# Causal similarities from stacked rounded and low pieces instead of fp32 products

**Profiler page.** One profiled execution on the slowest core, in us unless ns is written; L12 is line 12 of the kernel. 1 busy time (PEld: TensorE's weight loads), 2 busy tenths in 40 slices (PEclk: granted clock), 3 DMA queues, 4 the chain that ended last, 5 costly groups with the idle time before them and its releaser, 6 DMA issues. The chain is left out here.

```text
span 807.4 us, 14505 instructions; the slowest of 8 cores (799.9 to 807.4 us)
## 1 busy us (share of the span) xinstructions
PE 766.3 (95%) x4208; PEld 536.7 (66%) x4208; DVE 699.0 (87%) x2018; ACT 656.9 (81%) x1348; POOL 601.7 (75%) x697
## 2 busy tenths in 40 slices
PE   7778889999999999999999999999999999998886
PEld 6737556767676767666767676767676767676565
DVE  6786799999999999999999999999999997755546
ACT  6532789999999999899999999989899999975540
POOL 1542599898888898978888889898989898863410
PEclk9998899999999999999999999999999999999989
DMA  8200000020002000200020002000200000000000
GB/s 234 89 1 1 1 1 0 1 106 1 2 1 106 1 1 2 105 2 1 2 105 1 1 1 105 1 1 2 105 2 0 1 1 2 1 1 1 1 1 14
DMA packets 4520, 20.23 MB, mean 25 GB/s; under 512 B 2207, under 2 KB 2790, under 8 KB 3386
## 3 DMA queue, kind: packets, MB, share of 16 engines
q1 hardware_dynamic: 4442, 19.30, 6.8%
HBM read 19.04 MB, written 0.26 MB: 24 GB/s over the span
## 5 line engine op out<-in xcount | busy, mean ns | idle before, releaser
L982 POOL TENSOR_TENSOR k_wlow<-k_w,k_whigh 128x512 fp32r<-128x512 f32 x384 | 495.6, 1315 | 77.2 <-ACT k_whigh L1271 77.2
L1461 DVE SCALAR_TENSOR_TENSOR k_w<-bank,k_ew 128x512 f32<-128x512 f32 x512 | 346.0, 680 | 27.8 <-PE bank L1068 12.3
L1267 ACT ACTIVATE k_ew<-bank 128x512 f32<-128x512 f32 x512 | 302.8, 603 | 14.0 <-PE bank L1037 12.8
L1271 ACT ACTIVATE k_whigh<-k_w 128x512 fp32r<-128x512 f32 x384 | 244.7, 637 | 35.9 <-DVE k_w L1461 34.1
L1060 PE MATMUL bank<-k_whigh,k_thigh 128*128 128x512 f32 x384 | 215.9, 562 | 2.9 <-ACT k_kvs L1283 2.9
L1037 PE MATMUL bank<-k_pieces,k_sel 128*128 128x512 f16 x512 | 197.0, 386 | 3.9 <-DVE k_w L1461 3.5
L1068 PE MATMUL bank<-k_wlow,k_thigh 128*128 128x512 f32 x384 | 154.8, 403 | 0.0
L1065 PE MATMUL bank<-k_whigh,k_tlow 128*128 128x512 f32 x384 | 154.1, 401 | 0.0
L1063 PE MATMUL bank<-k_w,k_table 128*128 128x512 f32 x256 | 133.5, 603 | 0.0
L1037 PEld LDWEIGHTS bank<-k_pieces,k_sel 128*128 128x128 f16 x512 | 53.7, 105 | 85.2 <-issue 49.0
L1060 PEld LDWEIGHTS bank<-k_whigh,k_thigh 128*128 128x128 f32 x384 | 74.7, 195 | 25.3 <-issue 16.7
(11 more groups left out here) (303 smaller groups left out, 1123.5 us busy)
## 6 DMA issues: line engine op xcount, KB each, us to landing
k_table<-in_table SPq DMA_DIRECT2D x8, 2048.0 KB, 8.5
k_sel<-in_pair_sel SPq DMA_DIRECT2D x1, 512.0 KB
wtab<-in_w_tables SPq DMA_DIRECT2D x1, 288.0 KB, 3.1
bxcx<-in_ssm_bc SPq DMA_DIRECT2D x1, 256.0 KB, 3.9
wk<-in_wq_pk_keys SPq DMA_DIRECT2D x1, 256.0 KB, 5.3
out<-h SPq DMA_DIRECT2D x2, 128.0 KB, 2.0
e_w<-in_w SPq DMA_DIRECT2D x1, 130.0 KB
wq<-in_wq SPq DMA_DIRECT2D x1, 128.0 KB
```

Of the source, the lines that this page charges most:

```text
L982: G.tensor_tensor(wlow[:, r, :], wt[:, r, :], whigh[:, r, :].bitcast(F32), ALU.subtract).then_inc(s["wlow"], 1)
L1267: A.activation(ew[:, g % 4, :], Z[g % 4][:], ACT.Exp).then_inc(s["exp"], 1)
L1271: A.activation(whigh[:, g % RING, :], wt[:, g % RING, :], ACT.Copy).then_inc(s["whigh"], 1)
L1461: V.scalar_tensor_tensor(wt[:, g % RING, :], Z[g % 4][:], -SHIFT, ew[:, g % 4, :], ALU.is_ge, ALU.mult).then_inc(s["weight"], 1)
```

**Starting point.**

| what | value |
|---|---|
| median of 3 timed runs | 807.44 us (807.29 to 818.65) |
| the profiled execution: time, span | 809.16 us, 807.4 us |
| spans of the 8 cores | 799.9 to 807.4 us |
| PE busy | 766.3 us (95%) |
| DVE busy | 699.0 us (87%) |
| ACT busy | 656.9 us (81%) |
| POOL busy | 601.7 us (75%), of it `k_wlow` 495.6 us, 1315 ns each |

**Computes.**

```
scores, idx = top 16 of 64 x 64 product keys for each token    # two half keys, their sums
w = softmax(scores)                                            # over the 16 chosen
k = sum of w * keys_table[idx];  v = sum of w * values_table[idx]     # 4096 rows of each head
q = x @ Wq                                                     # 64 wide
sim = (q @ k.T) * 64 ** -0.5, masked causally, then softmax over the keys
out += (softmax @ v) @ Wo
```

**Modification.** The query is no longer copied once for two heads on 128 rows. For each head of a pair ACT writes a scaled copy in fp32r on rows 0 to 63 of `q2`, and DVE writes what the rounding left on rows 64 to 127. The scaled keys go to `kf` in fp32; ACT rounds them to `khigh`, POOL copies `khigh` to its own lower 64 rows, and DVE writes the difference to `klow`, whose lower rows stay zero. A similarity is then one pass with `khigh` and one with `klow`, each as wide as the causal part, where it was an fp32 product on the 128 rows. The mask's product stands between the two. The attention's steps all move two tiles later.

```diff
-    ATT = [dict(sim=9 + 4 * it, peak=10 + 4 * it, exp=12 + 4 * it, turn=13 + 4 * it, copy=14 + 4 * it, out=15 + 4 * it,
-                add=16 + 4 * it) for it in range(TT)]
+    ATT = [dict(sim=11 + 4 * it, peak=12 + 4 * it, exp=14 + 4 * it, turn=15 + 4 * it, copy=16 + 4 * it, out=17 + 4 * it,
+                add=18 + 4 * it) for it in range(TT)]
-        ks = sb("ks", [P, 2, S])
-        qs = sb("qs", [P, B, S])
+        kf = sb("kf", [D, S])
+        khigh = sb("khigh", [P, S], F32R)
+        klow = sb("klow", [P, S], F32R)
+        q2 = sb("q2", [P, B, 2, S], F32R)
...
+            def keys_twice(m):            # POOL, at tile 8
+                pool.wait_ge(s["khigh"], m + 1)
+                pool.wait_ge(s["wlow"], split_before((m + 1) * JT + 8) if m < N - 1 else N * PER_TURN)
+                G.tensor_copy(khigh[D:P, :], khigh[0:D, :].bitcast(F32)).then_inc(s["ktwice"], 1)
+                pool.wait_ge(s["ktwice"], m + 1)
...
             def sim(m, it):
...
-                    pe.wait_ge(s["qcopy"], hd // 2 * B + b + 1)
-                    pe.wait_ge(s["kready"], m + 1)
+                    pe.wait_ge(s["qcopy"], 2 * (hd // 2 * B + b) + 2)
+                    pe.wait_ge(s["qlow"], 2 * (hd // 2 * B + b) + 2)
+                    pe.wait_ge(s["ktwice"], m + 1)
+                    pe.wait_ge(s["klow"], m + 1)
...
-                if it:
-                    T.matmul(to[:, 0:w - P], qs[:, b, it * P:w], ks[:, hd % 2, 0:w - P], start=True, stop=True)
-                T.matmul(to[:, w - P:w], qs[:, b, it * P:w], ks[:, hd % 2, w - P:w], start=True, stop=False)
-                T.matmul(to[:, w - P:w], identb[:], cmask[:], start=False, stop=True).then_inc(s["sim"], 1)
+                T.matmul(to[:, 0:w], tokens, khigh[:, 0:w], start=True, stop=False)
+                T.matmul(to[:, w - P:w], identb[:], cmask[:], start=False, stop=False)
+                T.matmul(to[:, 0:w], tokens, klow[:, 0:w], start=False, stop=True).then_inc(s["sim"], 1)
...
             def copy_query(n):            # ACT, at tile 5, for two turns of four
-                A.activation(qs[:, n % B, :], X[:], ACT.Copy, scale=D ** -0.5).then_inc(s["qcopy"], 1)
+                for j in range(2):
+                    A.activation(q2[0:D, n % B, j, :], X[j * D:(j + 1) * D, :], ACT.Copy, scale=D ** -0.5).then_inc(s["qcopy"], 1)
+
+            def round_keys(m):            # ACT, at tile 8
+                act.wait_ge(s["kmade"], m + 1)
+                if m:
+                    act.wait_ge(s["ktwice"], m)
+                    act.wait_ge(s["klow"], m)
+                A.activation(khigh[0:D, :], kf[:], ACT.Copy).then_inc(s["khigh"], 1)
...
-                rows = slice(m // B % 2 * D, (m // B % 2 + 1) * D)
-                V.tensor_tensor(ks[rows, m // B % 2, :], Y[rows, :], kvs[D:P, :], ALU.mult).then_inc(s["kready"], 1)
+                if m:
+                    e.wait_ge(s["khigh"], m)
+                V.tensor_tensor(kf[:], Y[D:P, :], kvs[D:P, :], ALU.mult).then_inc(s["kmade"], 1)
+
+            def low_keys(m):              # DVE, at tile 10
+                e.wait_ge(s["khigh"], m + 1)
+                V.tensor_tensor(klow[0:D, :], kf[:], khigh[0:D, :].bitcast(F32), ALU.subtract).then_inc(s["klow"], 1)
+
+            def low_query(n, j):          # DVE, at tiles 6 and 8, for two turns of four
+                e.wait_ge(s["qcopy"], 2 * (n // B // 2 * B + n % B) + j + 1)
+                V.scalar_tensor_tensor(q2[D:P, n % B, j, :], X[j * D:(j + 1) * D, :], D ** -0.5,
+                                       q2[0:D, n % B, j, :].bitcast(F32), ALU.mult, ALU.subtract).then_inc(s["qlow"], 1)
```

More of the change, by code:

```diff
@@ L882, in memory_turns @@
             "tops", "zexp", "abready", "abturned", "hi", "lo", "pieces", "zready", "exp", "weight", "whigh", "vhigh", "wlow", "thigh",
-            "tlow", "product", "kvcopy", "qready", "qcopy", "zrow", "zrcopy", "zbcast", "kready", "vproj", "vready",
-            "sim", "peaked", "prob", "probt", "ptcopy", "attout", "added", "firstlow", "dve")}
+            "tlow", "product", "kvcopy", "qready", "qcopy", "zrow", "zrcopy", "zbcast", "vproj", "vready",
+            "sim", "peaked", "prob", "probt", "ptcopy", "attout", "added", "firstlow", "kmade", "khigh", "ktwice", "klow", "qlow", "dve")}
         block = c.enter_context(nc.Block())
@@ L997, in _ @@
                             inverse_pieces(n + 1)
+                    if n and jp == 8:
+                        keys_twice(n - 1)
                     if split(jp):
                         low_weights(n * JT + jp)
+            keys_twice(N - 1)
         @block.tensor
@@ L1100, in value_project @@
                     else:
-                        pe.wait_ge(s["kready"], m + 1)
+                        pe.wait_ge(s["kmade"], m + 1)
                 last = T.matmul(VP(m)[:, x * D:(x + 1) * D], kvs[:, x * P:(x + 1) * P], t["wo"][:, m // B, :],
@@ L1112, in sim @@
                 if i == 0:
-                    pe.wait_ge(s["qcopy"], hd // 2 * B + b + 1)
-                    pe.wait_ge(s["kready"], m + 1)
+                    pe.wait_ge(s["qcopy"], 2 * (hd // 2 * B + b) + 2)
+                    pe.wait_ge(s["qlow"], 2 * (hd // 2 * B + b) + 2)
+                    pe.wait_ge(s["ktwice"], m + 1)
+                    pe.wait_ge(s["klow"], m + 1)
                 to = places(m, it)[0]
+                tokens = q2[:, b, hd % 2, it * P:w]
                 if 0 < 4 * m + i and m < N - 1:
                     pe.wait_ge(s["prob"], 4 * m + i)
-                if it:
-                    T.matmul(to[:, 0:w - P], qs[:, b, it * P:w], ks[:, hd % 2, 0:w - P], start=True, stop=True)
-                T.matmul(to[:, w - P:w], qs[:, b, it * P:w], ks[:, hd % 2, w - P:w], start=True, stop=False)
-                T.matmul(to[:, w - P:w], identb[:], cmask[:], start=False, stop=True).then_inc(s["sim"], 1)
+                T.matmul(to[:, 0:w], tokens, khigh[:, 0:w], start=True, stop=False)
+                T.matmul(to[:, w - P:w], identb[:], cmask[:], start=False, stop=False)
+                T.matmul(to[:, 0:w], tokens, klow[:, 0:w], start=False, stop=True).then_inc(s["sim"], 1)
             def prob_turn(m, it):
@@ L1333, in _ @@
                             zr_copy(m)
+                        if jp == 8:
+                            round_keys(m)
                         for it, at in enumerate(ATT):
@@ L1353, in _ @@
             copy_kv(N - 1)
+            round_keys(N - 1)
             for it in reversed(range(TT)):
@@ L1515, in _ @@
                     step(0, i)
-            for half in range(2):
-                ch.add(V.memset(ks[half * D:(half + 1) * D, 1 - half, :], 0.0))
+            ch.add(V.memset(klow[D:P, :].bitcast(F32), 0.0))
             ch.add(V.memset(zp[:, :, 3:, :], 0.0))
@@ L1526, in _ @@
                             scale_keys(m)
+                        if m // B % 2 == 0 and jp in (6, 8):
+                            low_query(m, (jp - 6) // 2)
                         if jp == 9:
                             scale_values(m)
+                        if jp == 10:
+                            low_keys(m)
                         for it, at in enumerate(ATT):
@@ L1549, in _ @@
             scale_keys(N - 1)
+            low_keys(N - 1)
             scale_values(N - 1)
```

**Forecast.** TensorE paced the kernel before; after the change VectorE was to set the pace at about 40.6 us a turn. 807.4 + 12 - 1.6 + 1 = 819 us, put at 817 for a smaller low-key cost, range 802 to 829.

**Outcome.** The kernel now needs 2.7% more time.

The changed kernel takes 830.64 us (830.02 to 837.84) where the kernel before takes 808.29 us on the same chip: ratio 1.0274, 95% interval 1.0253 to 1.0296, so it is slower by 22 us. The prediction was 817 us with a range of 802 to 829. In the changed kernel's longest run, 837.84 us, the cores of one die had a granted clock of 0.94 to 0.95, and the ratio leaves this run out.

The account below looks back on a forecast made before the run.

Parts of the forecast that it names:

- TensorE sets the pace of the kernel before, with VectorE close behind: Middle turns before the change: TensorE busy 471.49 of 475.40 us, VectorE 451.83; VectorE has 2.0 us left per 39.7 us turn.
- TensorE gains 0.8 us a turn: Four similarity widths: 2.2 us against 1.15, about 1.05 less; 0.25 taken off for weight loads; TensorE's need falls to 38.6 us.
- VectorE pays 2.1 us a turn: Each turn: low keys 1.5 us, low queries 0.6; need 39.8 plus 0.9 idle, turn about 40.6; 13 turns add 12 us.
- The last two streamed turns give back 1.6 us: Last two streamed turns, without the table's split: VectorE is light, so they give back 2 x 0.8 us.
- ScalarE's and GpSimd's new copies fit into their slack: In the turns: the new copies on ScalarE and GpSimd fit into their slack; no time added for them.
- Behind the last turn: +1 us: After the last turn: keys pass ScalarE and GpSimd before the first similarity, adding 1 us.
- The way to the other side that the prediction named: VectorE's new work falls into idle time, TensorE stays the limit, 0.8 us saved over 15 turns: 796 us; no separate chance.

**Why the prediction was wrong.**

The main cause of the slowdown: VectorE got one to three more operations just in the first half of each turn, where it had little idle time to take them, and everything that TensorE needs of it came late. Without these low pieces the kernel takes 814.46 us in place of 830.64, so they cost 16.2 us of the 22. With as many operations whose results nobody reads at the same tiles it takes 826.87 us, and with those in the second half of the turn 814.23 us. So 12.4 of the 16.2 us are the amount of work in that place, and not the waits for the pieces themselves. Nor do the early operations slow GpSimd: its `k_wlow` takes 1317 ns on average with them and 1316 without. The other 3.8 us hold the waits for the pieces and the low keys' part of the path behind the last turn; they were not separated.

A query turn is one that brings new queries, two of every four; it has three low pieces, another turn has one. The prediction's steps:

- **TensorE sets the pace of the kernel before, with VectorE close behind.** Right. With the two-pass products alone, the low pieces and all that makes them left out, the kernel takes 799.99 us, 8.9 us less. TensorE was idle for 3.9 of 475.4 us in the middle turns.
- **TensorE gains 0.8 us a turn.** Too much. The widest similarity with its mask took 0.92 us (392.86 to 393.78) and takes 0.67 (443.31 to 443.98). Over all four widths the products and the mask hold TensorE for 2.0 us a turn in place of 2.4, and with the two-pass products alone the stream (the 15 turns between the first and the last copy of a turn's product) became shorter by 0.54 us a turn. One pass over 512 columns takes 0.31 us here and 0.23 in the table's products, where wide products follow each other. From the 1.05 us of the passes I had taken off 0.25 us a turn for loads that no longer hide; 0.51 had to go. That it is the loads is not shown by itself.
- **VectorE pays 2.1 us a turn, and its need over the whole turn, plus 0.9 us of idle time that stays, sets the pace.** This is the step that failed. Both terms were off. The work was less: a low key takes 0.72 us on average in the middle turns and not 1.5, a low query 0.69, and VectorE works for 38.7 us of a middle turn and not 39.8. The idle time that stays was more: 2.5 us a turn and not 0.9. VectorE is busy for 94.0% of the middle turns, less than the 95.0% before, and yet a turn grew by 1.2 us, more than the 0.9 of the forecast. The 2.0 us that it had left in a turn were not where the work went: counted over all cores and by VectorE's own tiles, only about 0.6 us of them lay in tiles 0 to 17 of a query turn, and 1.35 in the tiles behind. In the changed kernel 0.2 us are left in the first part and 1.7 in the second. The sum had to be made for the part of the turn and not for the turn. That 13 turns came out at 15 us more against the 12 forecast is in part luck: too much work times too little harm. (The 39.7 us that the sum started from are a mean over 15 turns; a middle turn of the kernel before takes 40.0 us.)
- **The last two streamed turns give back 1.6 us, since the table's split is absent there.** Wrong. From copy to copy they took 38.7 and 36.6 us before and take 40.3 and 37.3: 2.3 us more, which is 3.9 us of the miss. The first of them is a query turn, and the reason is the same as above: VectorE had 1.0 us left in its tiles 0 to 17 and has 0.4 now, while about 5 us of idle time lie in the tiles behind. The last one is another case. There VectorE is idle for 5.5 us in the first part, and TensorE still waits 0.8 us for the low keys, an operation of 1.7 us in this one turn. With an unread operation in its place the turn takes 36.3 us, and with the first similarity two tiles later 36.5.
- **ScalarE's and GpSimd's new copies fit into their slack; the shift by two tiles costs nothing** (it had no term). Both were wrong. The shift alone costs 5.0 us (813.87 us). With the products' -8.9 us that makes about 805 us, and the kernel without low pieces takes 814.46: 9.5 us more. Some 6 of them lie in the query turns, about 0.8 us in each of eight, and none in the other turns. What that kernel does differently from the kernel before in the query turns alone is that ScalarE copies the query twice (0.59 us each) where it did once (0.59). This points to ScalarE's second copy, but it was not run by itself. Behind the last turn the longer path takes 1.2 us more than with the products alone (9.9 against 8.6 from the last copy of a turn's product to the last row of `h`). The rest, some 2 us, is open.
- **Behind the last turn: +1 us.** The chain over ScalarE and GpSimd was seen, its second effect not. TensorE waits for 1.68 us before the first similarity of the last turn. On three cores, which kept the full clock, the last row of `h` comes 1.5 us later after the last copy than before (10.5 against 9.0). On the other five the granted clock fell to 0.50 (1.2 GHz), on the slowest core 0.9 us before the end of the wait and on the others 1.2 to 1.6 us after it, and the last row comes 4.0 to 4.8 us later. The slowest core is one of these.

Together the middle turns gave 15.1 us, the last two streamed turns 2.3 and what lies outside the stream 5.0, where the sum had 12, -1.6 and 1.

These two rows of the changed kernel show the wait and what the clock does to a product. The product with `k_khigh` over 512 columns takes 0.48 us in the stream at full clock and 0.77 here (start us, duration us, idle before):

```profile
745.29 1.10 PE L1114 MATMUL bank<-k_wo,k_kvs 128*128 128x64 f32 x8 [0.69 <-ACT k_kvs L1306]
748.07 0.77 PE L1133 MATMUL bank<-k_khigh,k_q 128*128 128x512 f32 x1 [1.68 <-POOL k_khigh L990]
```

In the 8 us up to 748 TensorE of this core was busy for 5.71 us; the clock fell at 747.1. From 748 to 758 TensorE was busy for 9.79 of 10 us at 0.50, and at 760.8 the clock was full again. The Trainium skill, page "TensorE: Matmul & The Clock Gate", section "What's actually happening", says that the throttled state is the default and that activity lifts it; the trace agrees, as the clock fell around the wait and came back after a stretch of work.

The profiles of all ten kernels bear the link out. Where TensorE has no wait in this place (the kernel before, the two-pass products alone, the later tiles alone, idle products in the wait) the clock stays full there on all 32 cores. Where it waits, cores fall to 0.50: 5 of 8 in the changed kernel and 5 of 8 with the first similarity later (1.7 us), 8 of 8 without the low queries (1.5 us), and 0, 5 and 7 of 8 without low pieces and with the unread operations early and late (1.0 us each).

The way to the other side that the prediction named, VectorE's new work falling into its idle time, was real as a mechanism: in the second half of a turn the work is free. It was only not where the change put it.

**What to carry to other kernels.**

An engine's idle time counts only in the stretch where the new work lands. Before adding work to the second busiest engine, cut the period into parts and read its idle time in each; a mean over the period hides a part that is full. When a wait in the list goes away by moving its consumer and the time stays, the producer is late with everything, so look at what it does and not at who waits. Where a queue is near its limit, an operation that nobody reads, at the place in question and at another, tells its price in two runs.

**What the runs showed of the hardware.**

- The difference of two SBUF tiles on VectorE has no fixed price beside a busy GpSimd. The low keys, 64x512, take 673 ns at least, 754 in the median and 1717 at most (in the last streamed turn):

```profile
L1505 DVE TENSOR_TENSOR k_klow<-k_kf,k_khigh x16: 673/754/1717, 140.4 to 746.7; 64x512 fp32r<-64x512 f32 x16
L1500 DVE TENSOR_TENSOR k_kf<-bank,k_kvs x16: 692/693/694, 135.9 to 745.3; 64x512 f32<-64x512 f32 x16
```

  The scaled keys of the same size, with one source in PSUM, stay within 692 and 694 ns. The Trainium skill, page "SBUF — State Buffer", section "Who interferes with whom", says that a VectorE operation with both inputs in SBUF contends with GpSimd's reads, and one with at most one SBUF input outside the two-port modes doesn't; the trace agrees. So the table's low piece (1264 ns for 384 elements) was no measure of work per element. At tiles 20, 23 and 30 a spare operation took 1173 ns in the median, at tiles 6, 8 and 10 it took 672.
- A one-pass product next to the short mask product takes 0.31 to 0.32 us for 512 columns from start to start, against 0.23 in the series of wide products, and about 0.13 for 128 columns, where a quarter of 0.23 would be 0.06. That is 0.07 to 0.09 us more for each.
- One wait of 1.7 us in a stretch already thin (5.71 us busy of 8) went with the half clock on five of eight cores, and one of 1.0 us on none, five or seven of eight, depending on the kernel. Which cores fall isn't told by their programs, which are the same. A fall costs a core 0.5 to 3.3 us up to the last row of `h`.
